# Spreading the 80 maxima units of a head pair by the width of the attention steps

### Which function is being tuned?

```python
q = _rmsnorm(q, q_rms_w)
k = _rmsnorm(k, k_rms_w)
bias = -dist[None, None] * omega_eff[None, :, None, None] * gate[:, :, None, :]
bias = jnp.where(causal[None, None], bias, -jnp.inf)
scale = 1.0 / math.sqrt(D)
scores = jnp.einsum('bihd,bjhd->bhij', q, k) * scale + bias
attn = jax.nn.softmax(scores, axis=-1)      # needs the maximum of each row of scores
y = jnp.einsum('bhij,bjhd->bihd', attn, v).reshape(B, T, H * D)
```

### Which lines change?

The number of units in a step follows its width: two in full and in 384-wide steps, one in 256-wide ones, none in 128-wide ones. Twelve full steps of a pair, given by THIRD, have three; the third comes behind the product with V. The sum stays 80, the order of the units, the two banks and the order of work in VectorE stay as they are.

```diff
+THIRD = {(0, 0), (1, 0), (1, 2), (1, 4), (2, 1), (2, 3), (2, 5), (2, 7), (3, 2), (3, 5), (3, 8), (3, 11)}
+UNITS = [(2, 2, 1, 0)[max(j - TPB * b, 0)] + ((b, j) in THIRD) for b, j in STEPS]
+assert sum(UNITS) == NMAX
...
         def max_units(iv, k):
 
             par, s_ = divmod(k, NSTEP)
-            for j in range(2):
-                m = LEAD + 2 * s_ + j
+            for j in range(UNITS[s_]):
+                m = LEAD + sum(UNITS[:s_]) + j
                 if iv == LAST and par + m // NMAX > 1:
                     return
                 yield NMAX * par + m, (par + m // NMAX) % 2, m % NMAX
...
+            def max_step(iv, par, at, mpar, m):
+                if m == 0:
+                    e.wait_ge(ld_a1[mpar], iv * 32 + 32 * (2 if par else 1))
+                if m in BLOCK_STARTS:
+                    e.wait_ge(ld_bm[MAXES[m][0]], iv * 32 + 16 * (at // NMAX) + 16)
+                e.wait_ge(mx_read, iv * (2 * NMAX) + (at - 1))
+                max_unit(m, mpar)
...
                         last.then_inc(s_done, 1)
                         if hd < len(units):
-                            at, mpar, m = units[hd]
-                            if m == 0:
-                                e.wait_ge(ld_a1[mpar], iv * 32 + 32 * (2 if par else 1))
-                            if m in BLOCK_STARTS:
-                                e.wait_ge(ld_bm[MAXES[m][0]], iv * 32 + 16 * (at // NMAX) + 16)
-                            e.wait_ge(mx_read, iv * (2 * NMAX) + (at - 1))
-                            max_unit(m, mpar)
+                            max_step(iv, par, *units[hd])
                     if not (iv == 0 and k < 2):
                         pv(iv, k - 2)
+                    for unit in units[2:]:
+                        max_step(iv, par, *unit)
                     for i, kind, upar, what in misc_at(iv, k):
                         misc(i, kind, iv, upar, what)
...
-                        reads = NMAX * par + LEAD + 2 * s_ + 2
+                        reads = NMAX * par + LEAD + sum(UNITS[:s_ + 1])
```

### Where does the old version spend its time?

The page is one execution under the profiler, slowest core; times in us unless marked ns, Lnnn a source line. Parts: engine busy times, 40 slices in busy tenths (PEclk is TensorE's granted clock), DMA queues, the critical chain, the costliest instruction groups (busy, mean ns, idle before and its releaser), DMA issues.

```text
span 1098.2 us, 22226 instructions
## 1 busy us (share of the span) xinstructions
PE 988.7 (90%) x7704; PEld 583.1 (53%) x7704; DVE 956.8 (87%) x2053; ACT 661.2 (60%) x1122; POOL 582.5 (53%) x480
## 2 busy tenths in 40 slices
PE   1789999954699999999999999999999999898996
PEld 0567777741244545545544544544544545697664
DVE  3788899884699999999999999999999997586798
ACT  2266666640166566666666666666666667556884
POOL 3789898640146556556556456455455457401354
PEclk9889999975599999999999999999999999999997
DMA  4225444349021321321321321321311200000002
GB/s 147 72 69 159 149 146 124 115 154 223 7 59 30 93 55 32 96 49 36 92 51 39 87 52 40 91 47 39 98 41 40 73 2 2 23 1 1 1 0 77
DMA packets 91576, 74.51 MB, mean 68 GB/s; under 512 B 9266, under 2 KB 86840, under 8 KB 91480
## 3 DMA queue, kind: packets, MB, share of 16 engines
q1 hardware_dynamic: 89944, 71.16, 22.7%
q0 software_dynamic: 1536, 2.11, 0.8%
HBM read 46.64 MB, written 27.61 MB: 68 GB/s over the span
## 4 chain that ended last, share of the span: by engine, by line
PE 51%; DVE 24%; issue 12%; DMA 4%; ACT 4%; POOL 3%; SPq 1%; DVEq 1%; ACTq 0%; POOLq 0%
PE PS L1023 13%; PE PS L1005 8%; DVE acc L407 7%; DVE mxp L1375 6%; PE PS L1056 6%; PE PS L1061 6%; PE PS L1106 4%; PE PS L924 4%; PE PS L1134 3%; DMA qT_d<-STQ 2%; DVE acc L404 2%; PE PS L1035 2%; DMA E<-L_tok_special_table_dram,spec_ids 2%; PE PS L1145 1%; DVE OT L1395 1%
## 5 line engine op out<-in xcount | busy, mean ns | idle before, releaser
L801 ACT ACTIVATE PB<-PS,bts 128x512 f32<-128x512 f32 (+3 forms) x640 | 383.5, 622 | 185.4 <-PE PS L1061 169.4
L407 POOL TENSOR_TENSOR acc<-acc,PB 128x512 f32<-128x512 f32 (+3 forms) x288 | 325.9, 1131 | 217.1 <-ACT PB L801 210.8
L1023 PE MATMUL PS<-PB,V 128*64 128x512 f32 (+3 forms) x1280 | 288.1, 528 | 0.0
L1375 DVE TENSOR_REDUCE mxp<-PS 128x1 f32<-128x512 f32 x384 | 255.6, 681 | 30.0 <-PE PS L1005 29.8
L1005 PE MATMUL PS<-A,BM 128*64 128x512 f16 (+3 forms) x1280 | 235.1, 365 | 29.2 <-DMA BM<-qT_d 11.2
L407 DVE TENSOR_TENSOR acc<-acc,PB 128x512 f32<-128x512 f32 (+3 forms) x288 | 244.5, 849 | 6.1 <-ACT PB L801 5.7
L1056 PE MATMUL PS<-B,A 128*64 128x512 f16 (+3 forms) x1280 | 228.9, 349 | 4.6 <-DMA B<-mrow 4.2
L1061 PE MATMUL PS<-B,A 128*64 128x512 f16 (+3 forms) x1280 | 228.7, 349 | 0.0
L1005 PEld LDWEIGHTS PS<-A,BM 128*64 128x64 f16 x1280 | 74.3, 110 | 108.1 <-DVE mxp L1375 47.5
L1372 DVE CUSTOM_DVE_ANT_0 PS<-PS,mask_m 128x128 f32<-128x128 f32 (+3 forms) x256 | 124.2, 494 | 8.3 <-issue 8.2
L1056 PEld LDWEIGHTS PS<-B,A 128*64 128x64 f16 x1280 | 77.7, 110 | 94.4 <-issue 58.3
(11 more groups left out here) (200 smaller groups left out, 1436.4 us busy)
## 6 DMA issues: line engine op xcount, KB each, us to landing
v_d<-VS SPq DMA_DIRECT2D x16, 512.0 KB, 2.6
qT_d<-STQ SPq DMA_DIRECT2D x8, 1024.0 KB, 6.0
kT_d<-STK SPq DMA_DIRECT2D x8, 1024.0 KB, 6.2
B<-qT_d SPq DMA_DIRECT2D x32, 256.0 KB, 4.5
A<-kT_d SPq DMA_DIRECT2D x32, 256.0 KB, 2.9
V<-v_d SPq DMA_DIRECT2D x32, 256.0 KB, 3.3
A<-kT_d SPq DMA_DIRECT2D x8, 512.0 KB
BM<-qT_d SPq DMA_DIRECT2D x32, 128.0 KB, 5.4
```

The lines of the kernel that those rows point to most:

```text
L407: eng.tensor_tensor(dst, dst, src, ALU.add).then_inc(sums[hd], 1)
L801: a.activation(PB[:, unit % P_RING, c0:], s_bank(unit)[:, c0:], ACT.Exp, bias=bts[:, par, hd, s_:s_ + 1], scale=0.125).then_inc(exp_done, 1)
L1023: last = pe.matmul(o_bank(b)[rows, c0:], V[:, j, rows], PB[:, (2 * k + hd) % P_RING, c0:], start=j == 0, stop=j == block_tiles(b) - 1)
L1375: v.tensor_reduce(to, src, AX.X, ALU.max).then_inc(mx_read, 1)
```

### What were the times without the change?

| | |
|---|---|
| median of 3 runs | 1099.87 us (1099.13 to 1101.04) |
| the profiled execution: its own time, its span | 1100.02 us, 1098.2 us |
| TensorE busy | 988.7 us, 90% |
| VectorE busy | 956.8 us, 87% |
| ScalarE busy | 661.2 us, 60% |
| GpSimd busy | 582.5 us, 53% |
| first and last score matmul (L1056) start at | 292.0 and 942.2 us |

### Did it help?

New time over old: 1.0157, so slower.

The changed kernel takes 1117.34 us (median of 4 runs, 1116.28 to 1117.70) against 1099.92 us for the kernel before in the same series. The ratio is 1.0157, 95% interval 1.0142 to 1.0172: 17 us slower.

What follows compares the result with a forecast made beforehand. TensorE and VectorE were both taken as nearly full in the attention, TensorE setting the pace in unhindered full steps. A gain of 22 us less a charge of 11 gave -11 us, so 1089 us, 8 times in 10 between 1070 and 1107.

Steps and rivals of the forecast that it cites:

- a gain of 22 us: Attention, narrow steps: half of the 44 us of TensorE's waits on VectorE goes, 22 us; the rest is usual coupling.
- a charge of 11: Full steps with a third unit: a quarter of 96 steps pay a 0.47 us deficit each, 11 us.
- That the narrow steps make VectorE late: Narrow attention steps: a unit costs VectorE 0.68 us at any width, TensorE's other work shortens; TensorE waits behind them.
- 44 us of idle time before weight loads: Maxima loads in 610 us of attention: waits on VectorE of 33.4 + 11.0 = 44 us, half expected to go.
- That three quarters of the third units find room: Full steps: easy stretches absorb the 0.47 us deficit, so only a quarter of 96 steps are charged, 11 us.
- The slack that was to absorb them: VectorE in easy stretches: about 0.32 us per full step, from 1.78 us in 12, shared with the two-unit neighbour.
- 0.68 us of reading less 0.2 us of TensorE's work: Each full step's third unit: VectorE pays 0.68 us, TensorE's step gains only about 0.2, leaving a 0.47 us deficit.
- The rival in the forecast: Full steps: no VectorE slack, 96 third units charge 45 us against 22 to 44 removed, about 1110 us; slower: 0.24.

### Why was the prediction wrong?

The prediction was 1089 us, faster, with a range of 1070 to 1107 us. The kernel took 1117.3 us, 17.4 us slower than the 1099.9 of the kernel before.

**The main cause.** The change moves reads of maxima from narrow steps, where they cost TensorE little, into full steps, where VectorE was full. TensorE may be only two units ahead of VectorE, so where VectorE is late TensorE stands still. A stall here is what a matmul starts later than the width of the one before it, at 2.4 GHz, allows. Over the attention TensorE's own time stayed (623.1 and 623.7 us), and its stalls rose from 26.9 to 43.8 us: that is the 17 us. With a third of the change, four third units per pair and not twelve, the kernel took 1105.1 or 1107.2 us depending on the steps that took them, 5 to 7 us above the kernel before. The forecast's sum was a gain of 22 us less a charge of 11; measured were a gain of 11 and a charge of 28. Both terms were mis-sized, the charge by more. (The gain is the stalls gone from the 128-wide steps, the charge all that came elsewhere.)

**That the narrow steps make VectorE late: right, but worth half of what was said.** The 128-wide steps do give back all of their stalls, 1.40 us per pair or 11 us in all where 22 were forecast, and run in 5.16 instead of 7.94 us per pair. The 256-wide ones, with one unit fewer, gave nothing back. The error was the base of the number: 44 us of idle time before weight loads was taken for lost time of TensorE. Loads overlap with matmuls, and by the starts of the matmuls themselves TensorE lost 26.9 us in the whole attention, part of it in full steps.

**That three quarters of the third units find room: wrong, and the larger miss.** The forecast charged 11 us, a quarter of 96 third units at 0.47 us. The stalls of the 32 steps of 384 and 512 rose from 1.15 to 4.14 us per pair, and those of the 256-wide steps from 0.43 to 1.49, since VectorE arrives there late from the full steps. The largest of these, at (1, 6), shows it: with four third units per pair it was 1.24 us where one of them stood in (1, 4), two steps ahead, and there was none where they stood elsewhere. Over the eight pairs these rises are 28 us, about 0.3 us for each of the 92 third units (the last pair has eight, not twelve). Booked to the narrow steps instead, the 8 us of the 256-wide ones would make it a gain of 3 and a charge of 20; either way both terms missed. The slack that was to absorb them was read from one stretch of 12 us in which VectorE was busy 10.22 us; the stretch beside it had 11.86, and over 610 us it was 96% busy. Slack in one step doesn't help another beyond two units, and behind a third unit VectorE soon meets a job of its own, the output of a block or the negation of the maxima, that takes the rest. With two third units moved one step later, out of steps that end with the negation, the kernel took 1114.7 us: one wait went, others of 0.97 and 0.53 us per pair came.

**What the price of a third unit is made of.** The forecast had 0.68 us of reading less 0.2 us of TensorE's work. The runs show two things more. A bank that used to be wanted again 2.2 us after it was written is wanted after 1.5 us, and in between VectorE often has an addition that stands behind GpSimd's: at one such step 1.25 us for the addition and 0.69 us for the read, and TensorE stood still for 0.47 us. And the length of a read counts only where it isn't hidden: with nine of twelve third reads cut to 32 columns the kernel took 1115.4 us, hardly less, as the addition behind them only began earlier and waited longer for GpSimd (1036 ns in place of 928). With GpSimd's additions cut to 32 columns as well, the same cut of the reads brought 6.9 us (1098.5 to 1091.6).

**Contention with GpSimd isn't the main cause.** VectorE's additions stand behind GpSimd's, but the change didn't make them longer: 928 ns on average after 1004. With GpSimd's additions cut to 32 columns in both kernels they took 1084.8 and 1098.5 us, still 13.6 us or 1.3% apart. It adds some 4 of the 17 us. The Trainium skill says in "SBUF — State Buffer", section "Who interferes with whom", that VectorE and GpSimd take their shared ports under an exclusive lock, so that one of them blocks; the traces agree as far as an addition with two SBUF inputs goes: it took 928 ns beside GpSimd's full additions and 691 ns beside the short ones.

**The rival in the forecast came nearest, in part by luck.** It said that without slack the freed narrow steps only leave VectorE idle and every third unit charges its 0.47 us; it gave 1110 us, and a slower kernel had a chance of 0.24. It had the sign and the missing slack, and was 7 us short. But its terms were both too large, 45 us charged and 22 to 44 gained where the stalls show 28 and 11, and only their difference came near.

**What stays open.** Of the 13.6 us that remain with GpSimd's additions cut, 6.9 are the length of nine of the third reads. The other 6.7 us are located but not proved: 0.7 us per pair more in the step (1, 2), where VectorE has the negation, an addition and the output of a block ahead of the read; 0.3 in (0, 2); and 0.5 at the first scores of block 3, whose start waits for the row of maxima. Contention may have a part in them: GpSimd's first addition of a block was not cut, and with both cuts VectorE's 128-column additions, which meet it, took 852 ns on average against 538 ns with GpSimd's cut alone. That the shorter narrow steps leave this row less time is argued and was not tried. No run had a third bank for the maxima, and none had TensorE make the third unit ahead of the product with V.

### What carries over to other kernels?

Before spreading work "evenly", write down for each kind of step what each of the coupled engines needs, in a steady state; moving work away from a step where the partner engine waits a little to one where the engine itself is full makes it worse. Take the lost time of TensorE from gaps between matmul starts against their widths, not from idle time before weight loads. With a ring of two buffers, ask how long after its writing each buffer is wanted again and what stands ahead of its read; an addition put ahead of one read in twelve steps of forty, and ahead of the negation in three, cost 46 us here.

### What did the runs show of the hardware?

- VectorE's addition of 512 columns took 691 to 706 ns on average in the three kernels with GpSimd on short operations, and 926 to 1076 ns in the seven with GpSimd's additions of 1279 to 1310 ns beside it; one that began inside GpSimd's took 1.25 us and ended 0.54 us after it. Shortening the VectorE instruction ahead of such an addition by 0.49 us (0.69 to 0.19) lengthened the addition by the same 0.49 us (1.23 to 1.72).
- VectorE's reads of 512 columns take 0.68 us each, but two in a row took 1.27 to 1.28 us: in a row the next starts 0.60 us after the one before it.
- In the attention of all ten kernels TensorE's time without its stalls is the same to 3 us (621.5 to 624.6 us), of which its matmul widths at the full clock make 613.3 us in every one. The page calls it busy 96 to 99% from 310 to 920 us in all of them but one (91%, where the addition stands ahead of the third read): the busy time of modelled, pipelined matmuls hid part of stalls of 13 to 44 us.
